# A decoder layer on one core: unsplit fp32 projections, ranks for pairs of sequences, 35 expert tiles, a tail with its order written out

## The chip, the cores and the metric

The kernel runs on one core of a Trainium2 chip. The metric is the device time of one execution in microseconds (us), lower is better. A core has TensorE (PE), VectorE (DVE), ScalarE (ACT), GpSimd (POOL) and SyncE (SP); each runs its own list of instructions in order, and they wait for each other through semaphores. SBUF is the on-chip memory of 128 partitions, PSUM the eight banks of 128 x 512 fp32 that TensorE writes.

## The reference

All in fp32, for x of 16 sequences of 128 tokens by 256:

```python
x = _layernorm(x + _L0_attn_ref(x, ...), axis=-1)
x = _layernorm(x + _L0_xattn_ref(x, ctx_2048, mask_SxS2_bc0, mask_BxS2_bk0, ...), axis=-1)
x = _layernorm(x + _L0_ffn_ref(x, ...), axis=-1)
```

The first is causal attention with 16 heads over low-rank latents: q = rmsnorm(x wq_a) wq_b, with a rotated part of 64 and a plain part of 128; keys and values from a latent of 64 and one rotated key of 64. The second is attention to a context with 32 query heads of 8 in 8 groups, a mask and biases. The third is

```python
top_vals, top_idx = jax.lax.top_k(x_flat @ w_router, TOP_K)      # 2 of 8 experts
probs = jax.nn.softmax(top_vals, axis=-1)
h = jnp.square(jax.nn.relu(jnp.einsum('nc,ecd->ned', x_flat, w_fc)))
y = jnp.einsum('ned,edc->nec', h, w_proj)
out = jnp.einsum('nec,ne->nc', y, w_tok)
```

## The kernel before, in words

**Set-up.** Weights of the first attention are folded (key part into the query weights, value part into wo, giving `VO`). To multiply in the fast format `fp32r`, an fp32 operand is split into a high part (a rounding copy on ScalarE, names in h) and a low part (a subtraction on VectorE or GpSimd, names in l), and a product is three matmuls: high x high, high x low, low x high (`split_matmul`, L639). So are treated the latents' weights `wah`, `wal`, the cross-attention's `xwh`, `xwl`, and x, x1, the context and the attention output (`xTh`/`xTl`, `xch`/`xcl`, `OTxh`/`OTxl`), the last ones for each sequence. Matmuls on plain fp32 tiles, as the scores and the output `VO` product, appear in the trace as two records each.

**The loop.** `pipeline` runs `step(j)` for j from -2 to B+4 on every engine, with B = 16. Each `step` is an order written by hand: a list of small functions for sequences j+2, j+1, j, j-1, j-2 and j-3, which stand at different stages, so that one step does the work of one sequence in all. The first attention (`mla_`) goes in four chunks of 4 heads: query (bank qb), rotation of its first 64 columns (two products on VectorE, L1366 and L1370, a sum on GpSimd, L1840), transposition, copy to `QT` (L1379), scores (bank sa), mask and maximum on VectorE, subtraction on GpSimd (L1845), exp on ScalarE, transposition, values (bank ob), norm, then the output product and the layer norm that gives x1 (`mla_norm`, L1421). The cross-attention (`xat_`) does the same in eight chunks of 4 heads for 128 keys: score (L767), mask (L1463), maximum (L1466), GpSimd's subtraction (L1851), exp, transposition, copy, values (bank xo). Bank mb serves all small products of it and of the routing.

**Routing.** `route_top` takes the two best experts of each token, `route_hot` makes a 0/1 row of them (L1521, L1523), `route_count` counts on TensorE how many tokens ahead chose the same expert, `route_rank` adds the running base, `route_slots` picks a token's two places (L1544, one instruction per choice), and `route_scatter` writes token numbers to these places in HBM by indirect DMAs of GpSimd (L1896), two per sequence. Sequences 0 to 11 (`NA` = 12) go this sparse way; the last `TC` = 4 are computed densely, with every expert.

**The end.** At step 15 (`tables_at`) VectorE builds the tables of tiles (`tables`), SP loads the scattered numbers, and the eight expert projection weights are split (`wpj_split`: ScalarE high, VectorE and GpSimd low). From step 16 on, `early_rounds` puts the tile rounds between the other work: 31 tiles of 128 tokens (`NT`), each gathered by GpSimd (L1907), transposed, multiplied with its expert's first weight (`tile_hidden`), squared (L1611), transposed, multiplied again (`tile_project`) and stored. Then the dense part (`hidden`, `project`, `accumulate`, 4 sequences as 512 columns) runs over eight experts, and beside each, `beside(e)`, the rows of one or two sparse sequences: two gathers of y (L1979), sum with weights, norm, store.

Of the kernel before, what the change touches and what calls it, by code (L numbers as in the profile page):

```python
# [47 lines left out]
TC = 4  # L48
# [11 lines left out]
def decoder_layer(nc, io):  # L60
    with ExitStack() as ctx:
# [29 lines left out]
        wah = sb("wah", [128, KT_D, 320], F32R)  # L91
        wal = sb("wal", [128, KT_D, 320], F32R)
# [28 lines left out]
        h2h = sb("h2h", [128, 2, KT_D, 512], F32R)  # L121
        h2l = sb("h2l", [128, 2, KT_D, 512], F32R)
# [4 lines left out]
        xwh = sb("xwh", [128, KT_D, 640], F32R)  # L127
        xwl = sb("xwl", [128, KT_D, 640], F32R)
# [10 lines left out]
        xTh = sb("xTh", [128, KT_D, 128], F32R)  # L139
        xTl = sb("xTl", [128, KT_D, 128], F32R)  # L140
# [33 lines left out]
        xch = sb("xch", [128, 4, 128], F32R)  # L174
        xcl = sb("xcl", [128, 4, 128], F32R)
# [17 lines left out]
        OTxh = sb("OTxh", [128, KT_D, 128], F32R)  # L193
        OTxl = sb("OTxl", [128, KT_D, 128], F32R)
# [29 lines left out]
        wa = loaded("wa", [128, KT_D, 320])  # L224
        xw = loaded("xw", [128, KT_D, 640])
        setup_only.close()

        x2T = sb("x2T", [128, KT_D, TC * 128])
# [3 lines left out]
        topi = sb("topi", [128, E], U32)  # L232
        topf = sb("topf", [128, B, 2])
        oh = sb("oh", [128, E])
        ohs = sb("ohs", [128, E], BF16)
        slots = sb("slots", [128, E])
# [28 lines left out]
        x2c = OTa[:].rearrange("p (t h) c -> p t (h c)", t=TC)  # L265
# [36 lines left out]
        a_xs = sem("a_xs")  # L302
# [33 lines left out]
        w_xs = sem("w_xs")  # L336
# [25 lines left out]
        w_oT = sem("w_oT")  # L362
# [21 lines left out]
        r_u = sem("r_u")  # L384
        d_id = sem("d_id")
# [26 lines left out]
        f_ld = sem("f_ld")  # L412
        f_hi = sem("f_hi")
        f_lo = sem("f_lo")
        f_v = sem("f_v")
        f_p2 = sem("f_p2")
# [27 lines left out]
        def pipeline(eng, step):  # L444

            for j in range(-2, B + 5):
                step(j)

# [4 lines left out]
        def tables_at(j):  # L453

            return j == TABLES_AT

        def wpj_at(j, n):

            return [n] if j == TABLES_AT and n < E else []

        def early_rounds(j, n):

            r = (j - EARLY_FROM) * EARLY_K + n - 2
            return [r] if j >= EARLY_FROM and r < LAST_EARLY else []

        def later_rounds():

            return range(LAST_EARLY, NT + 2)

        def beside(e):  # L470

            return range(e * NA // E, (e + 1) * NA // E)
# [12 lines left out]
        def _(sp):  # L485
# [42 lines left out]
            def step(j):  # L528

                if tables_at(j): load_table()  # L530
                if there(j + 2): load_xT(j + 2)
# [1534 lines left out]
```

## Time and profile before

| | |
|---|---|
| median of 3 runs | 849.18 us (847.7 to 852.0) |
| the profiled execution's own time | 853.93 us |
| its span, first to last instruction | 852.1 us |
| TensorE matmul busy | 729.3 us, 86% |
| TensorE weight load busy | 631.6 us, 74% |
| VectorE busy | 671.3 us, 79% |
| GpSimd busy | 457.6 us, 54% |
| ScalarE busy | 423.6 us, 50% |
| mean granted TensorE clock | 0.948 of full |
| chain that ended last | DVE 41%, PE 33%, issue 15%, ACT 4%, POOL 3%, DMA 2% |

Busy time is a sum over the span; where one engine is the limit in a stage, its share in that stage is what counts. The chain is followed back from the last instruction to what released it, and "issue" is time in it in which an engine waited for nothing that the profile shows. Records of matmuls overlap, as they are pipelined; the distance between two starts says how long one keeps the engine.

### The profile page before, as it was taken

What the parts mean: (1) busy time and instruction counts of PE and PEld (TensorE: products, weight loads), DVE (VectorE), ACT (ScalarE), POOL (GpSimd) and SP (SyncE); (2) the same over time, 40 slices, a digit from 0 to 9 for tenths busy, and PEclk for the clock granted to TensorE, in tenths of its full rate; (3) what the DMA queues carried; (4) which work ended last, traced back from release to release, by engine and by line L of the source; (5) the groups of instructions that cost most, each with busy time, mean ns of one, the idle gap of its engine ahead of it and who ended that gap; (6) DMA issues with size and microseconds to landing.
All of it is one profiled execution on the core that took longest, in us unless ns stands there. A gap on an engine that the chain in (4) does not pass through costs nothing.

```text
span 852.1 us, 17029 instructions
## 1 busy us (share of the span) xinstructions
PE 729.3 (86%) x5628; PEld 631.6 (74%) x5628; DVE 671.3 (79%) x1610; ACT 423.6 (50%) x989; POOL 457.6 (54%) x613
## 2 busy tenths in 40 slices
PE   2748888989999999999999999999967788987981
PEld 2537777877878888787888878788866667876871
DVE  1425677889999999999999999999988555545785
ACT  0413345564646465464646546465545355655440
POOL 0024357575676756567675656757555634513661
PEclk9958999999999999999999999999979799998997
DMA  8150000002010001001010110100000122323331
GB/s 311 68 203 20 19 3 20 20 8 16 13 20 8 20 9 27 19 9 20 9 20 10 25 19 9 20 9 14 8 17 26 38 76 69 109 68 107 106 103 62
DMA packets 33556, 37.41 MB, mean 44 GB/s; under 512 B 7392, under 2 KB 30816, under 8 KB 32832
## 3 DMA queue, kind: packets, MB, share of 16 engines
q1 hardware_dynamic: 30064, 29.11, 11.5%
q0 software_dynamic: 3408, 7.23, 3.1%
q8 instruction: 48, 0.79, 0.4%
q14 instruction: 36, 0.29, 0.2%
HBM read 27.98 MB, written 8.34 MB: 43 GB/s over the span
## 4 chain that ended last, share of the span: by engine, by line
DVE 41%; PE 33%; issue 15%; ACT 4%; POOL 3%; DMA 2%; DVEq 0%; SPq 0%; POOLq 0%; ACTq 0%
DVE Px L1463 7%; PE qb L639 5%; PE ob L639 5%; DVE QT L1379 4%; PE sa L639 4%; PE mb L639 4%; PE sa L682 3%; DVE xTl L1340 2%; DVE slotj L1544 2%; PE sx L777 2%; DVE Pa L1384 2%; DVE rcos L1370 2%; DVE mxx L1466 1%; DVE PTa L1732 1%; PE ob L703 1%
## 5 line engine op out<-in xcount | busy, mean ns | idle before, releaser
L1851 POOL TENSOR_TENSOR Px<-Px,mxx 128x512 f32<-128x512 f32 x128 | 133.0, 1045 | 70.0 <-DVE mxx L1466 69.7
L1123 ACT ACTIVATE Px<-Px 128x512 f32<-128x512 f32 x128 | 80.6, 631 | 53.9 <-POOL Px L1851 53.7
L1131 ACT ACTIVATE PTx<-sx 128x512 f32<-128x512 f32 x128 | 76.1, 595 | 55.8 <-PE sx L777 55.1
L1840 POOL TENSOR_TENSOR Qs<-rcos,rsin 128x256 f32<-128x256 f32 x64 | 46.6, 728 | 89.8 <-DVE rcos L1370 89.7
L1845 POOL TENSOR_TENSOR Pa<-Pa,mxa 128x512 f32<-128x512 f32 x64 | 67.0, 1046 | 51.2 <-DVE mxa L1391 51.2
L1466 DVE TENSOR_REDUCE mxx<-Px 128x4 f32<-128x512 f32 x128 | 87.8, 686 | 4.4
L1463 DVE TENSOR_TENSOR Px<-sx,comb 128x512 f32<-128x512 f32 x128 | 87.0, 680 | 3.7 <-PE sx L767 3.4
L777 PE MATMUL sx<-ident,Px 128*128 128x128 f32 x512 | 80.0, 280 | 0.3 <-ACT PTx L1131 0.2
L682 PE MATMUL sa<-KT,QT 128*128 128x128 f32 x512 | 70.6, 282 | 3.0 <-ACT PTa L1089 2.0
L703 PEld LDWEIGHTS ob<-kv,PTa 128*128 128x128 f32 x512 | 64.7, 195 | 6.7 <-issue 2.8
L682 PEld LDWEIGHTS sa<-KT,QT 128*128 128x128 f32 x512 | 65.7, 197 | 5.4 <-DVE QT L1379 3.3
L767 PE MATMUL sx<-KX,QX 128*128 128x512 f32 x128 | 59.7, 466 | 11.3 <-DVE Px L1463 10.2
L703 PE MATMUL ob<-kv,PTa 128*128 128x65 f32 x512 | 67.7, 276 | 1.6 <-ACT PTa L1089 1.4
L777 PEld LDWEIGHTS sx<-ident,Px 128*128 128x128 f32 x512 | 61.4, 145 | 5.2 <-issue 3.8
L639 PE MATMUL ob<-VO,OTa 128*128 128x256 f32 x256 | 58.0, 380 | 0.0
L1077 ACT ACTIVATE Qs<-qb 128x256 f32<-128x256 f32 x64 | 24.5, 383 | 62.4 <-PE qb L639 59.4
L639 PEld LDWEIGHTS ob<-VO,OTa 128*128 128x128 f32 x256 | 47.4, 190 | 6.1 <-ACT OTa L1093 0.2
L1611 DVE TENSOR_TENSOR hs<-sa,hre 128x256 f32<-128x256 f32 x31 | 13.1, 422 | 48.1 <-ACT hre L1160 41.1
L1379 DVE COPY QT<-qb 128x512 f32<-128x512 f32 x64 | 43.6, 681 | 7.5 <-PE qb L671 7.4
L671 PE MATMUL qb<-ident,Qs 128*128 128x128 f32 x256 | 40.7, 282 | 10.0 <-POOL Qs L1840 9.9
L1391 DVE TENSOR_REDUCE mxa<-Pa 128x4 f32<-128x512 f32 x64 | 43.9, 685 | 6.5
L1384 DVE TENSOR_TENSOR Pa<-sa,causal 128x512 f32<-128x512 f32 x64 | 43.3, 677 | 3.4 <-PE sa L682 3.4
(292 smaller groups left out, 2159.2 us busy)
## 6 DMA issues: line engine op xcount, KB each, us to landing
stage<-in_wqnT SPq DMA_DIRECT2D x1, 2048.0 KB, 11.2
stage<-in_wo SPq DMA_DIRECT2D x1, 2048.0 KB, 13.1
xT<-in_xT SPq DMA_DIRECT2D x16, 128.0 KB
stage<-in_wfc SPq DMA_DIRECT2D x1, 2048.0 KB, 7.8
stage<-in_wpj SPq DMA_DIRECT2D x1, 2048.0 KB, 12.1
x_res<-in_x SPq DMA_DIRECT2D x16, 128.0 KB
ctxT<-in_ctxT SPq DMA_DIRECT2D x16, 128.0 KB
x_hbm<-x SPq DMA_DIRECT2D x16, 128.0 KB, 3.0
```

Of the source, the lines that this page charges most:

```text
L639: last = pe.matmul(out, w, m, start=(k == 0), stop=(k == len(terms) - 1))
L682: last = pe.matmul(bank[:, j * 128:(j + 1) * 128], QT[:, j * 128:(j + 1) * 128], KT[:], start=True, stop=True)
L703: last = pe.matmul(ob[:, j * 65:(j + 1) * 65], PTa[:, n % 2, j * 128:(j + 1) * 128], kv[:], start=True, stop=True)
L777: last = pe.transpose(sx[1][:, j * 128:(j + 1) * 128], Px[:, n % NPX, j * 128:(j + 1) * 128], ident[:])
L1123: act.activation(Px[:, n % NPX, :], Px[:, n % NPX, :], ACT.Exp, scale=XAT_SCALE).then_inc(b_ex, 1)
L1131: act.activation(PTx[:, n % 2, :], sx[1][:], ACT.Copy).then_inc(b_pT, 1)
L1379: dve.tensor_copy(QT[:], qb[:]).then_inc(v_qT, 1)
L1384: dve.tensor_tensor(masked, sa[n % 2][:].rearrange("p (h s) -> p h s", h=HC), causal[:].unsqueeze(1).to_broadcast([128, HC, 128]), ALU.add ...
L1463: dve.tensor_tensor(masked, sx[0][:].rearrange("p (h s) -> p h s", h=HC), comb[:].unsqueeze(1).to_broadcast([128, HC, 128]), ALU.add).then ...
L1466: dve.tensor_reduce(mxx[:, n, :], masked, AX.X, ALU.max).then_inc(w_mx, 1)
L1845: gp.tensor_tensor(scores, scores, mxa[:].unsqueeze(2).to_broadcast([128, HC, 128]), ALU.subtract)\
L1851: gp.tensor_tensor(scores, scores, mxx[:, n, :].unsqueeze(2).to_broadcast([128, HC, 128]), ALU.subtract)\
```

## The change

1. **No parts for four products.** `wah`/`wal`, `xwh`/`xwl`, `xTh`/`xTl`, `xch`/`xcl`, `OTxh`/`OTxl` and the functions that made them (`mla_split`, `xat_split_ctx`, `xat_split_x` as a split, `xat_out_lo`) go. Latents, cross-attention projections and its output multiply fp32 tiles `xT`, `x1T`, `ctxT`, `OTx` with `wa` and `xw`, two matmuls in place of six. `xat_x_take` copies x1's transpose (ScalarE).
2. **Ranks for two sequences at once** (`BATCH` = 2), after every odd one: casts on ScalarE (`route_cast`, `route_slots_cast`), one comparison for both sequences and choices, up to eight small counting matmuls, the product that picks the places on GpSimd (`route_pick`) and its sum on VectorE; four scatters in a row.
3. **Fourteen sparse sequences, two dense:** `TC` = 2, `NA` = 14, `NT` = 35. The dense part has 256 columns in place of 512 and uses banks qb and ob in turn; the square for its low part is made on GpSimd (`expert_square`).
4. **Orders.** Every `step` has a new order; `pipeline` ends with step 15, and what follows stands written out per engine. The weight split (`wpj_split`), the tables and the tiles are no longer inside the loop's steps: tiles begin after the last cross-attention, rows 0 to 2 stand beside the dense part and most rows behind it. In the loop, SP's `load_xT(j + 2)` moves behind `store_x2(j - 3)`, the latents of a sequence move one step earlier, and its fourth query and third scores too.

```diff
-TC = 4
+TC = 2
...
             def mla_latents(i):
-                have(pe, a_xs, i, 2, 2)
+                have(pe, d_x, i, 16, 16)
                 freed(pe, a_oT, i, NCA, 1)
-                terms = []
-                for k in range(KT_D):
-                    terms += [(xTh[:, k, :], wah[:, k, :]), (xTh[:, k, :], wal[:, k, :]), (xTl[:, k, :], wah[:, k, :])]
-                split_matmul(ob[:, 0:320], terms).then_inc(p_a, 1)
+                split_matmul(ob[:, 0:320], [(xT[:, k, :], wa[:, k, :]) for k in range(KT_D)]).then_inc(p_a, 1)
...
             def xat_qkv(i):
-                have(pe, b_xs, i, 2, 2)
-                have(pe, w_xs, i, 2, 2)
-                for lo, hi, t0 in ((0, 256, 0), (256, 384, 2)):
...
+                have(pe, b_xs, i, 1, 1)
+                have(pe, d_c, i, 16, 16)
+                split_matmul(mb[:, 0:256], [(x1T[:, k, :], xw[:, k, 0:256]) for k in range(KT_D)])
+                split_matmul(mb[:, 256:384], [(ctxT[:, k, :], xw[:, k, 256:384]) for k in range(KT_D)]).then_inc(q_qkv, 1)
...
             def xat_project(i):
                 have(pe, b_oT, i, 1, 1)
-                have(pe, w_oT, i, 1, 1)
...
+                split_matmul(mb[:, 0:D], [(OTx[:, k, :], xw[:, k, 384:640]) for k in range(KT_D)]).then_inc(q_y, 1)
...
-                    dve.tensor_scalar(oh[:], eidx[:], topf[:, i, 0:1], None, ALU.is_equal).then_inc(r_oh, 1)
...
+                    dve.tensor_tensor(ohp[:, 0:n], eidx[:].unsqueeze(1).unsqueeze(1).to_broadcast([128, n, TOPK, E]),
+                                     topf[:, i + 1 - n:i + 1, :].unsqueeze(3).to_broadcast([128, n, TOPK, E]),
+                                     ALU.is_equal).then_inc(r_oh, 1)
...
+                    gp.tensor_tensor(slotp[:, 0:n], ohp[:, 0:n],
+                                     slots[:, 0:n, :].unsqueeze(2).to_broadcast([128, n, TOPK, E]), ALU.mult).then_inc(r_pr, 1)
...
+                    dve.tensor_reduce(slotf[:, i + 1 - n:i + 1, :], slotp[:, 0:n], AX.X, ALU.add).then_inc(r_sl, 1)
...
+            def token_ids():
+                pe.wait_ge(t_tab, 2)
+                pe.wait_ge(a_pT, B * NCA)
+                pe.matmul(sa[0][:, 0:NT], idf, pick, start=True, stop=True).then_inc(t_ids, 1)
...
-            for j in range(-2, B + 5):
+            for j in range(-2, B):
                 step(j)
```

On VectorE, behind the sixth maximum of a step, the picking of places. Before (`slotj` is its scratch, `slotu` the places as integers):

```order
L1463 TENSOR_TENSOR Px<-sx,comb 128x512
L1466 TENSOR_REDUCE mxx<-Px 128x4
L1544 SCALAR_TENSOR_TENSOR slotj,slotf<-eidx,topf,slots 128x8 x2
L1547 CAST slotu<-slotf 128x2
L1463 TENSOR_TENSOR Px<-sx,comb 128x512
L1466 TENSOR_REDUCE mxx<-Px 128x4
L1425 TENSOR_TENSOR xcl<-ctxT,xch 128x256
```

Now, in every second step:

```order
L1865 TENSOR_TENSOR Px<-sx,comb 128x512
L1868 TENSOR_REDUCE mxx<-Px 128x4
L1939 TENSOR_REDUCE slotf<-slotp 128x4
L1865 TENSOR_TENSOR Px<-sx,comb 128x512
L1868 TENSOR_REDUCE mxx<-Px 128x4
L1790 COPY QT<-qb 128x512
```

Two selections and a cast are gone; one sum over GpSimd's product is left.

On GpSimd, the scatters of the token numbers in the loop. Before:

```order
L1881 TENSOR_TENSOR vx<-qkv,zero 128x8x8
L1832 TENSOR_TENSOR kv<-kvn,zero 128x64
L1851 TENSOR_TENSOR Px<-Px,mxx 128x512
L1845 TENSOR_TENSOR Pa<-Pa,mxa 128x512
L1896 DMA ids_hbm<-tok,slotu 16384x1 x2
L1851 TENSOR_TENSOR Px<-Px,mxx 128x512 x3
```

Now:

```order
L2419 TENSOR_TENSOR Px<-Px,mxx 128x512 x2
L2408 TENSOR_TENSOR Qs<-rcos,rsin 128x4x64
L2419 TENSOR_TENSOR Px<-Px,mxx 128x512
L2476 DMA ids_hbm<-tok,slotu 16384x1 x4
L2419 TENSOR_TENSOR Px<-Px,mxx 128x512
L2413 TENSOR_TENSOR Pa<-Pa,mxa 128x512
L2375 TENSOR_TENSOR ve<-mv,ln_eps 128x1
```

The four scatters stand in one piece, ahead of a chunk of the cross-attention, the first attention's subtraction (L2413) and the root for x1 (L2375).

On TensorE, the end of the last cross-attention (`L996` forms the token numbers from the tables, `L962` is the first tile's transposition):

```order
L798 MATMUL sx<-ident,Px 128x128 x4
L808 MATMUL xo<-PTx,vx 32x128 x4
L798 MATMUL sx<-ident,Px 128x128 x4
L996 MATMUL sa<-hsq 128x35
L808 MATMUL xo<-PTx,vx 32x128 x8
L822 MATMUL mb<-ident,OxT 128x128 x4
L828 MATMUL mb<-ident,Ox 128x128 x2
L668 MATMUL mb<-xw,OTx 128x256 x2
L840 MATMUL mb<-ident,x 128x128 x2
L962 MATMUL sa<-ident,xg 128x128 x2
```

And before, where the token numbers are formed (L843), in step 15:

```order
L703 MATMUL ob<-kv,PTa 128x65 x4
L767 MATMUL sx<-KX,QX 128x512
L689 MATMUL sa<-ident,Pa 128x128 x4
L777 MATMUL sx<-ident,Px 128x128 x4
L843 MATMUL mb<-hsq 128x31
L710 MATMUL ob<-ident,Oa 128x128 x2
L767 MATMUL sx<-KX,QX 128x512
L703 MATMUL ob<-kv,PTa 128x65 x4
```

Before, tiles and cross-attention alternated behind the loop, and the matmul that forms the token numbers stood beside the first attention's chunks (L689, L703); now it stands ahead of the last two value chunks, and the first tile behind the last x2's transposition.

## Rows read from the trace of the kernel before

**Rows 1.** Windows: stretch, length, busy PE PEld DVE ACT POOL, PEclk, DMA, GB/s.
```profile
279.04:316.27 37.23, 35.43 (x299) 30.79 (x298) 35.94 (x85) 20.92 (x49) 23.81 (x34) 1.00 0.07 16
628.70:633.30 4.60, 0.02 (x1) 0.00 (x0) 4.31 (x20) 0.00 (x0) 1.53 (x2) 0.60 0.00 0
```

**Rows 2.** Timeline of DVE, x1 of sequences 0, 3, 13, 15: start, length, instruction.
```profile
97.07 0.40 DVE L1421 TENSOR_SCALAR x<-r,mv,rs 128x256 f32<-128x256 f32 x1
...
210.94 1.02 DVE L1421 TENSOR_SCALAR x<-r,mv,rs 128x256 f32<-128x256 f32 x1
...
583.26 1.02 DVE L1421 TENSOR_SCALAR x<-r,mv,rs 128x256 f32<-128x256 f32 x1
...
662.81 1.02 DVE L1421 TENSOR_SCALAR x<-r,mv,rs 128x256 f32<-128x256 f32 x1
```

**Rows 3.** The same view in one step of the loop.
```profile
278.96 1.84 DVE L1340 TENSOR_TENSOR xTl<-xT,xTh 128x256 fp32r<-128x256 f32 x1
280.72 0.68 DVE L1463 TENSOR_TENSOR Px<-sx,comb 128x512 f32<-128x512 f32 x1
...
301.28 0.16 DVE L1516 CAST topf<-topi 128x2 f32<-128x2 uint32 x1
...
302.69 0.42 DVE L1366 TENSOR_TENSOR rsin<-qb,sine 128x256 f32<-128x256 f32 x1
...
311.32 0.55 DVE L1544 SCALAR_TENSOR_TENSOR slotj<-eidx,topf,slots 128x8 f32<-128x8 f32 x1
...
312.99 0.69 DVE L1463 TENSOR_TENSOR Px<-sx,comb 128x512 f32<-128x512 f32 x1
```

**Rows 4.** Timeline of POOL at the start of that step.
```profile
278.46 2.04 POOL L1851 TENSOR_TENSOR Px<-Px,mxx 128x512 f32<-128x512 f32 x2
```

**Rows 5.** Groups by line and shape: count, busy us, mean ns, idle before.
```profile
L1851 POOL TENSOR_TENSOR Px<-Px,mxx 128x512 f32<-128x512 f32 x128 | 133.0, 1045 | 70.0 <-DVE mxx L1466 69.7
...
L1486 DVE TENSOR_TENSOR OTxl<-mb,OTxh 128x256 fp32r<-128x256 f32 x16 | 6.6, 414 | 0.0
...
L1902 POOL TENSOR_TENSOR wpjl<-stage,wpjh 128x512 fp32r<-128x512 f32 x4 | 5.1, 1272 | 3.4 <-ACT wpjh L1152 3.4
```

**Rows 6.** Timeline of PE: first latents, the step's parts, a dense expert's projection.
```profile
41.78 0.38 PE L639 MATMUL ob<-wah,xTh 128*128 128x320 f32 x1 [3.26 <-DVE xTl L1340]
...
290.02 0.39 PE L639 MATMUL ob<-wah,xTh 128*128 128x320 f32 x1
...
292.62 0.64 PE L787 MATMUL xo<-PTx,vx 128*32 128x128 f32 x16
...
785.60 0.28 PE L639 MATMUL qb<-wpjh,h2h 128*128 128x256 f32 x1
...
788.44 0.40 PE L639 MATMUL sa<-x2Th,wfch 128*128 128x512 f32 x1
```

**Rows 7.** Chain that ended last: start, length, what (x: records).
```profile
37.82 1.40 DVE xwl L1314
...
161.71 3.46 PE ob L639 x16
```

**Rows 8.** Timeline of POOL in the last stage, row gathers and a root.
```profile
778.79 1.00 POOL L1979 DMA_INDIRECT Px<-y_hbm,posu  x1 [5.91 <-DVE posu L1602]
...
781.36 0.95 POOL L1979 DMA_INDIRECT Px<-y_hbm,posu  x1 [0.30 <-issue]
...
799.98 0.83 POOL L1809 TENSOR_TENSOR rsc<-vec,mhalf 128x1 f32<-128x1 f32 x1
```

**Rows 9.** Timeline of DVE, the square of two tiles that follow each other.
```profile
743.21 0.42 DVE L1611 TENSOR_TENSOR hs<-sa,hre 128x256 f32<-128x256 f32 x1 [1.14 <-ACT hre L1160]
...
745.34 0.42 DVE L1611 TENSOR_TENSOR hs<-sa,hre 128x256 f32<-128x256 f32 x1 [1.04 <-ACT hre L1160]
```

**Rows 10.** Timeline of PE, one tile round from hidden to hidden.
```profile
759.38 0.58 PE L639 MATMUL sa<-wfch,xth 128*128 x1 [0.44 <-issue]
...
762.85 0.28 PE L639 MATMUL sa<-wfch,xth 128*128 x1
```

More of the change, by code:

```diff
@@ new lines, in route_count @@
+                    counted(before, 0, 0, 0, 1, True, False)
+                    counted(every, 0, 0, 1, n + 1, False, False)
+                    counted(every, 0, 1, 1, n + 1, False, False)
+                    for s in range(1, n):
+                        counted(before, s, 0, s, s + 1, False, False)
+                        counted(every, s, 0, s + 1, n + 1, False, False)
+                        counted(every, s, 1, s + 1, n + 1, False, False)
+                    for s in range(n):
+                        last = counted(before, s, 1, s, s + 1, False, True)
@@ L923, in step @@
-                for r in early_rounds(j, 15): tile_round(r)
-                if there(j + 1): mla_query_T(j + 1, 2)
+                if there(j - 2): xat_project(j - 2)
+                if there(j + 1): mla_scores(j + 1, 2)
+                if there(j + 2): mla_latents(j + 2)
             expert_of = {}
@@ new lines, in _ @@
+            xat_probs_T(15, 6)
+            xat_values(15, 5)
+            xat_probs_T(15, 7)
+            token_ids()
+            xat_values(15, 6)
+            xat_values(15, 7)
+            xat_unfold(15)
+            xat_out_T(15)
+            xat_project(15)
+            route_T(15)
+            tile_T(0)
+            route_logits(15)
+            tile_T(1)
+            tile_hidden(0)
+            tile_T(2)
+            tile_hidden(1)
+            tile_T(3)
+            tile_hidden_T(0)
+            tile_hidden(2)
@@ new lines, in _ @@
+            tile_project(32)
+            hidden(0, 0)
+            tile_hidden_T(34)
+            tile_project(33)
+            hidden(0, 1)
+            tile_project(34)
+            hidden(0, 2)
+            project(0, 0)
+            project(0, 1)
+            hidden(0, 3)
+            hidden(0, 4)
+            project(0, 2)
+            project(0, 3)
+            hidden(0, 5)
+            project(0, 4)
+            hidden(0, 6)
+            hidden(0, 7)
+            project(0, 5)
+            project(0, 6)
@@ L1030, in _ @@
+            project(0, 7)
         @block.scalar
@@ L1730, in accumulate @@
                     if e > 0:
[L1731 to L1738 removed]
+                        dve.wait_ge(f_ac, 2 * (u - 1) + t + 1)
@@ L1796, in _ @@
-            row_norm(NA - 1)
-            norm_stats()
-            norm()
+            mla_norm(15)
+            xat_max(14, 5)
+            xat_norm(13)
+            xat_max(14, 6)
+            xat_bias(15)
+            xat_max(14, 7)
+            xat_mask(15)
+            wpj_split(1)
+            route_top(13)
+            wpj_split(3)
+            xat_keys(15, 0)
+            xat_keys(15, 1)
+            route_hot(13)
+            wpj_split(5)
+            wpj_split(7)
+            xat_max(15, 0)
@@ new lines, in _ @@
+            xat_norm(15)
+            tile_low(0)
+            route_top(15)
+            split(0)
+            tile_low(1)
+            gaps(0)
+            gaps(1)
+            tile_square(0)
+            shares(0)
+            tile_low(2)
+            shares(1)
+            tile_square(1)
+            tile_low(3)
+            tile_hidden_low(0)
+            weights()
+            tile_square(2)
+            tile_low(4)
+            tile_hidden_low(1)
+            tile_square(3)
+            tile_low(5)
```

1692 lines of the change are left out of this document (1131 added, 561 removed).

## The prediction

> **What bounds the kernel now.** I read the windows by stage first, then the starts of one instruction that occurs once per sequence, then one step engine by engine, then the chain of waits, and last the end of the program.
>
> Between 279.04 and 316.27 us one whole step of the loop lies: 37.23 us, with VectorE busy 35.94, TensorE 35.43, GpSimd 23.81 and ScalarE 20.92, at the full granted clock [rows 1]. The normalised x1 of sequences 0, 3, 13 and 15 starts at 97.07, 210.94, 583.26 and 662.81 us [rows 2]: ten steps of 37.23 us, three early ones of 38.0 on average, and two late ones with 79.55 together. After x1 of sequence 15 the program runs another 189.3 us.
>
> In the step VectorE never waits: each instruction starts about 0.08 us before the one ahead of it is recorded as ended. So the cost of a VectorE instruction is the distance to the next start. It is 1.76 us for the low part of xT, 1.41 us for the three instructions from topf to the next rotation, and 1.67 us for the two slot selections and the cast [rows 3]. GpSimd's two subtractions started at 278.46 and lasted 2.04 us, and the low part ends 0.3 us after them [rows 4]; a subtraction of its shape from PSUM takes 0.414 [rows 5]. TensorE's own work in the step is less: take out its waits for VectorE, GpSimd and ScalarE and the groups at their usual distances add up to about 34.7 us (an estimate; the step has some 2.5 us of such gaps). VectorE is the bound, TensorE is 2.5 us behind it.
>
> **The loop, part by part.** *VectorE, removed per step:* xTl 1.76; three more low parts (context, x1, OTx) at 0.414 less the overlap of 0.08, 1.0; one-hot work 1.41; selection and cast 1.67. That is 5.8 us [rows 3, 5]. (The two short additions of the ranks are halved as well; I leave that out.) *Added per two steps:* one comparison of 32 columns and one reduction. The trace has no such pair in the loop. The nearest rows are topf's cast, 0.16, and the second selection with GpSimd in its way, near 1.0 by half of the 1.67 and more [rows 3]: 0.3 to 2.0 for both. I take 0.8, nearer the low end because the comparison is short once it starts, so 0.4 per step. VectorE: 37.2 - 5.8 + 0.4 = 31.8 us.
>
> *TensorE:* six parts of 320 columns, six of 256 and six of 128 take 290.02 to 292.62, 2.60 us, and the six of the output projection about 0.80 [rows 6]; the 0.80 is an estimate, six parts at the 0.118 that a 256-wide part takes in the dense stage (24 in 2.84 us) and 0.09 for the start. In their place come fp32 products. VO's sixteen records of 256 columns (eight fp32 products) take 3.46 us, 0.2165 each [rows 7]; scaled by columns, two products each of 320, 256 and 128 take 1.08 + 0.87 + 0.43 = 2.38, and the output projection 0.87. So 3.40 becomes 3.25: TensorE stays at 34.7 us, with up to 0.1 for eight small counting products per two steps.
>
> The Trainium skill ("FP8 and Floating Point Precision", TensorE Precision Notes) has true fp32 as four passes; three parts are three. By passes alone this change costs TensorE time. The trace agrees for wide operands, 0.433 us against 0.118 for one part of 256 columns [rows 6, 7]; rival 2 prices it.
>
> *ScalarE* loses two copies and gains two casts per two steps, at 21 of 37 us busy. *GpSimd* gains one small product; its scatters come four in a row every second step instead of two in each. One takes 1.28 us from issue to issue, if scatters go as the gathers of the end do (two in 2.57) [rows 8], so GpSimd is away 5.1 us at once, ahead of a probability chunk, of the first subtraction of the next sequence, and of mla_norm, on which the next x1 waits. It has over 10 us of slack per step, so I cost it not as work but as jitter. SP: load_xT moves behind x2's store, and is needed only at the end of the step; cover over 20 us, so nothing. If that cover went, mla_latents would be late by one landing.
>
> TensorE is late next. A loop whose order is fixed reaches the bound less well when two engines are near it (31.8 and 34.7), so I take 35.3; the ends are 34.7 and 37.2 (the order leaves what it finds).
>
> *Start:* latents(0) waits 3.26 us for xTl at 41.78, and xwl's 1.40 before it goes too [rows 6, 7], as do ScalarE's copies of the weights. Gain 0 to 4.7; I take 4.6. x1(0) at 92, with 0.5 for rounding.
>
> *Early steps:* 113.9 us for three, with the expert weights' low parts in them. The TensorE work of these steps is smaller and the parts are the same; 35 each, 105 (100 to 112).
>
> *Steps 3 to 14:* eleven of 35.3, 388.
>
> *Step 14 to 15:* before, 13 to 15 took 79.55, since ScalarE, VectorE and GpSimd split eight expert weights there and VectorE built the tables [rows 1, 2]. All that moves behind x1(15), and the matmuls of a next sequence are missing. The chain of the last four chunks with the projection is some 17 us; I take 27.
>
> x1(15): 92 + 105 + 388 + 27 = 612, against 662.8.
>
> **The tail.** *To the first tile, 41 us.* GpSimd must do twelve subtractions at 1.05, four weight parts at 1.27 [rows 5], four scatters at 1.28 [rows 8] and, by an estimate from the loop's durations, 5 us of small ones: 27.7 us. VectorE's list up to the last maximum comes to 25 us in the same way. So the last maximum ends near +26.5. Behind it stands the table work, 4.60 us [rows 1], which TensorE awaits in token_ids ahead of the last two value chunks; then fold, unfold, norm, projection, x2 and its transpose. From the last maximum to that transpose I estimate 13.2 us. 40, and one more for a slower clock in this thin stretch.
>
> *Tiles, 76 us.* All 35 rounds now run alone. Undisturbed rounds before are 2.13 us apart [rows 9]; 34 of them are 72.4, and 3.6 for filling and the splits among the first. Gathers take 1.28 of 2.13 us on GpSimd and are hidden; rings of four (gathers) and three (stores) leave 6 us for landings.
>
> *Two dense sequences, 33.5 us from the last tile_hidden.* An expert now is 24 products of 256 columns: 2.84 us [rows 6], 22.7 for eight. The last tile steps are woven in (4 us). GpSimd now squares (16 at some 0.73, the price of its 256-column operations) and issues four row gathers at 2.57 between; that delays project(6) and (7) by about 3 us, and sums and norm take 3.8.
>
> *Rows, 44.5 us.* Rows 4 to 13 come when the dense part is over: GpSimd issues two gathers per row, 2.57 us, and the root, about 1.2 (0.83 is its longer half) [rows 8]. Ten gathers 25.7, ten roots 12, then landing, three more roots, norm and store 6.8. VectorE's 2.1 per row is hidden by that. Before, most rows ran beside the dense part.
>
> Sum: 612 + 41 + 76 + 33.5 + 44.5 = 807 us of span. The profiled execution took 853.93 with a span of 852.1, so 808.8 by its own clock, 5.3% below it. It is the slowest of those shown, 0.56% over the median of 849.18; scaled by that, **804 us**. A difference under about 0.5% can't be told from none in this kernel.
>
> **Rivals.**
> 1. *The loop keeps its 37.2 us.* The four scatters in a row, or a ring of waits through the query bank (query, copy, rotation, sum, transposition, copy; I estimate 5.2 us a turn, four turns, plus queueing), hold it there. For it: the ring needs 21 us bare and passes five queues each turn. Against: the order spreads the turns. Eleven steps at +1.9 and the early ones at +1: 828.
> 2. *fp32 costs its passes.* Were the parts replaced priced at the 0.118 us of a 256-wide part in a long row, three are 0.354 against 0.433 for fp32 [rows 6, 7]; over all widths TensorE's step grows by 0.6 us instead of shrinking by 0.15. Sixteen steps at 0.75: 816. Against: the 18 parts took 2.60 us [rows 6], not the 2.0 that this price gives.
> 3. *The tail is shorter.* If GpSimd does much of its list before x1(15), and the roots run at 0.85, x1(15) to the first tile takes 33 and rows 38: 790.
> 4. *Slower: the clock falls in the tile stage.* After a gap in the rounds, 759.38 to 762.85 holds one round in 3.47 us, nearly twice the 1.9 us that its twelve parts at 0.118 and four transposes need at full rate (an estimate): most of it ran at the lower of the two levels, 1.2 instead of 2.4 GHz [rows 10]. Were all rounds and the dense part so, 35 x 1.34 + 23 = 70 us: 874. It decides from about 2.9 us per round on, with the dense part slowed too. Against: matmuls fill 1.9 of 2.13 us, and the stretches around ran at the higher level; before, the gap came from cross-attention in between, which is gone. The Trainium skill ("TensorE: Matmul & The Clock Gate", Part 1) ties the rate to how busy the array has been, and these rows, which follow a gap, agree.
>
> **How the numbers follow.** Forecast 0.58; rival 1 0.15; rival 2 0.08; rival 3 0.10; rival 4 0.06; several together 0.03. The range runs from 784 (loop at 34.7, early steps 100, and part of rival 3) to 834 (rival 1 with 5 us more in the tail). Faster is the forecast with rivals 1 to 3, 0.91, less 0.02 for rival 1 with a tail 20 us longer than taken: 0.89. The same gets that 0.02 and a third of the mixtures, 0.03; slower gets rival 4 and the other mixtures, 0.08.
>
> **What would show it.** Right: x1 starts 35 to 35.6 apart, VectorE idle about a tenth of a step on TensorE, no 1.8 us subtraction; x1(15) near 612; tile squares 2.1 to 2.2 apart; two-gather distances of 3.4 to 4 us per row at the end. Wrong: steps above 36.5, TensorE waiting for GpSimd behind the four scatters; tile rounds above 2.5; or a first tile later than 50 us after x1(15).

## The result, and the profile after it

The changed kernel takes 843.87 us (median of nine runs, 841.1 to 846.2), the kernel before 851.08 us on the same chip (nine runs, 847.7 to 853.0). The ratio is 0.991, 95% interval 0.990 to 0.993: faster by 0.9%, where 5.3% was forecast. 843.87 lies outside the range of 784 to 834.

From the page of the changed kernel: the busy time by engine, and the granted clock in 40 equal slices of the span (in tenths of the full rate):

```profile
span 842.0 us, 16684 instructions
PE 710.8 (84%) x5500; PEld 608.5 (72%) x5500; DVE 606.0 (72%) x1454; ACT 410.9 (49%) x971; POOL 477.0 (57%) x652
...
PEclk9959999999998999999999999989998759999855
```

The normalised x1 (L1832 now) starts at these times, which answer to [rows 2]:

| | x1(0) | x1(3) | x1(14) | x1(15) | first tile square | last tile square | end |
|---|---|---|---|---|---|---|---|
| forecast | 92 | 197 | 585 | 612 | 653 | 729 | 807 |
| changed kernel | 96.38 | 196.80 | 603.45 | 632.53 | 686.32 | 762.11 | 842.0 |
| gap to the forecast, new in this stretch | +4.4 | -4.6 | +18.6 | +2.1 | +12.8 | -0.2 | +1.9 |

Up to x1(3) the sum holds to 0.2 us, though by two misses that cancel, 4.4 and -4.6. Two stretches carry the miss: the loop from step 3 to 14, 18.6 us, and the way from x1(15) to the first tile, 12.8 us.

**The loop.** The eleven steps take 34.73, 40.41, 36.38, 39.19, 34.77, 37.60, 34.73, 39.09, 34.75, 40.25 and 34.75 us. Every second one, from the first that scatters, is long; the 36.38 behind the first long one holds a stall of another kind (last section). Two neighbours, by the windows view (busy time of each engine, then the granted clock, 1.00 being the full rate, the DMA share and GB/s), as [rows 1] show the step before:

```profile
382.28:419.88 37.60, 34.54 (x296) 29.89 (x290) 30.85 (x73) 20.79 (x49) 25.86 (x37) 1.00 0.06 15
419.88:454.61 34.73, 34.53 (x304) 30.16 (x298) 31.07 (x75) 20.86 (x49) 21.78 (x32) 1.00 0.06 17
```

TensorE works 34.5 us in both. VectorE is down from 35.94 to 31. The whole 2.87 us between them is time in which TensorE waits, at one place. GpSimd's rows there (start, duration, line, operation, and in brackets the idle time before it and what ended it):

```profile
402.47 1.07 POOL L2476 DMA_INDIRECT ids_hbm<-tok,slotu  x1 [0.89 <-ACT slotu L1368]
403.85 0.96 POOL L2476 DMA_INDIRECT ids_hbm<-tok,slotu  x1 [0.31 <-issue]
405.11 0.96 POOL L2476 DMA_INDIRECT ids_hbm<-tok,slotu  x1 [0.30 <-issue]
406.38 0.96 POOL L2476 DMA_INDIRECT ids_hbm<-tok,slotu  x1 [0.30 <-issue]
407.36 1.05 POOL L2419 TENSOR_TENSOR Px<-Px,mxx 128x512 f32<-128x512 f32 x1
408.36 1.04 POOL L2413 TENSOR_TENSOR Pa<-Pa,mxa 128x512 f32<-128x512 f32 x1
```

and what follows from the last of them on ScalarE and TensorE:

```profile
409.43 0.63 ACT L1294 ACTIVATE Pa<-Pa 128x512 f32<-128x512 f32 x1 [5.94 <-POOL Pa L2413]
410.12 0.66 PE L715 MATMUL sa<-ident,Pa 128*128 128x128 f32 x4 [2.85 <-ACT Pa L1294]
```

Four scatters, 4.9 us from the first start to the subtraction behind them; the causal subtraction Pa of the next sequence starts at 408.36; its exponential waited 5.94 us, and TensorE, whose queue has the transpose next, 2.85. There are five such waits in the eleven steps (2.85, 2.86 or 3.03 us).

The other four such steps are 1.5 to 2.8 us longer still, with the same wait (3.03 us in the first, 2.85 or 2.86 in the others). There the granted clock fell, as in these windows around the wait that ended at 259.53:

```profile
257.80:258.80 1.00, 0.00 (x0) 0.00 (x0) 0.00 (x0) 0.00 (x0) 1.00 (x3) 0.92 0.00 0
258.80:259.80 1.00, 0.27 (x2) 0.27 (x2) 0.02 (x1) 0.90 (x2) 0.92 (x4) 0.50 0.00 0
...
263.80:264.80 1.00, 1.00 (x7) 1.00 (x6) 0.00 (x0) 0.00 (x0) 0.01 (x1) 0.50 0.00 0
264.80:265.80 1.00, 1.00 (x8) 1.00 (x7) 0.39 (x1) 0.00 (x0) 0.00 (x0) 0.67 0.00 0
265.80:266.80 1.00, 1.00 (x10) 0.99 (x10) 0.93 (x4) 0.00 (x1) 0.00 (x0) 1.00 0.00 0
```

TensorE idles, the grant goes from 1.00 to 0.50 (from 2.4 to 1.2 GHz) and stays there while TensorE is already full of work again. Waits of the same 2.85 us did not all end alike. Behind the one that ended at 336.15 the clock fell; behind the one that ended at 410.12, in the step of 37.60 us above, it stayed at 1.00:

```profile
338.00:339.00 1.00, 1.00 (x6) 1.00 (x6) 0.48 (x1) 0.14 (x1) 1.00 (x3) 0.50 0.00 0
...
412.00:413.00 1.00, 1.00 (x11) 1.00 (x11) 0.44 (x1) 0.01 (x1) 1.00 (x3) 1.00 0.11 16
```

The Trainium skill ("TensorE: Matmul & The Clock Gate", Part 1) ties the rate to how busy the array has been; the fall behind an idle stretch agrees with that; that one of two equal waits was followed by no fall is shown here, not explained.

**To the first tile.** It took 53.8 us in place of 41. The last four scatters of the program, and the reading of the slot table by SP that waits for them, and then the rows of the kernel before for the same, two scatters and the reading:

```profile
653.07 1.06 POOL L2476 DMA_INDIRECT ids_hbm<-tok,slotu  x1 [0.17 <-issue]
...
656.96 0.95 POOL L2476 DMA_INDIRECT ids_hbm<-tok,slotu  x1 [0.30 <-issue]
...
667.80 0.32 SPq L526 DMA_DIRECT2D hsq<-ids_hbm  x1
669.99 0.24 DVE L1976 TENSOR_SCALAR hsq<-row,own 128x35 f32<-128x35 f32 x1 [2.95 <-DMA hsq<-ids_hbm]
```

```profile
611.49 1.04 POOL L1896 DMA_INDIRECT ids_hbm<-tok,slotu  x1 [0.52 <-DVE slotu L1547]
612.84 0.97 POOL L1896 DMA_INDIRECT ids_hbm<-tok,slotu  x1 [0.30 <-issue]
...
618.52 0.33 SPq L564 DMA_DIRECT2D hsq<-ids_hbm  x1
```

14.73 us from the issue of the first scatter to the reading, against 7.03 before, where moreover nobody waited. And the clock was low in two pieces of this passage, from 640.9 to 647.8 and again from 661.3 until the fourth tile:

```profile
661.30:692.00 30.70, 21.96 (x113) 15.73 (x105) 15.92 (x63) 10.31 (x26) 12.41 (x15) 0.50 0.19 54
```

### The profile page after: what moved, and what is told of

Same layout as the page of the kernel before. It is cut to its first block, busy times and chain, and to the rows that moved or that the text cites. A ratio compares the mean times of both kernels' runs of the same rounds, so it can differ in the third digit from the quotient of the medians.

```text
span 842.0 us, 16684 instructions
## 1 busy us (share of the span) xinstructions
PE 710.8 (84%) x5500; PEld 608.5 (72%) x5500; DVE 606.0 (72%) x1454; ACT 410.9 (49%) x971; POOL 477.0 (57%) x652
## 4 chain that ended last, share of the span: by engine, by line
PE 57%; DVE 14%; POOL 10%; issue 10%; ACT 4%; DMA 3%; another core or an unknown queue 0%; SPq 0%; POOLq 0%; DVEq 0%; ACTq 0%
PE qb L668 6%; PE ob L668 6%; PE sa L708 5%; PE sa L668 5%; PE ob L729 5%; PE sx L798 5%; PE mb L668 3%; PE xo L808 3%; PE qb L697 3%; PE sa L715 3%; PE sx L788 3%; POOL Px L2535 3%; POOL ids_hbm L2476 2%; PE mb L776 2%; PE ob L736 2%
## 5 line engine op out<-in xcount | busy, mean ns | idle before, releaser
L2413 POOL TENSOR_TENSOR Pa<-Pa,mxa 128x512 f32<-128x512 f32 x64 | 66.6, 1041 | 87.2 <-DVE mxa L1802 87.2
L1294 ACT ACTIVATE Pa<-Pa 128x512 f32<-128x512 f32 x64 | 40.4, 632 | 71.8 <-POOL Pa L2413 71.8
L708 PE MATMUL sa<-KT,QT 128*128 128x128 f32 x512 | 74.1, 291 | 0.8 <-DVE QT L1790 0.8
L708 PEld LDWEIGHTS sa<-KT,QT 128*128 128x128 f32 x512 | 69.0, 204 | 5.4 <-issue 3.1
L729 PE MATMUL ob<-kv,PTa 128*128 128x65 f32 x512 | 65.1, 270 | 1.1 <-ACT OTa L1306 1.1
L2491 POOL DMA_INDIRECT xg<-x_hbm,ids x35 | 33.3, 952 | 48.7 <-PE sa L962 40.2
L715 PE MATMUL sa<-ident,Pa 128*128 128x128 f32 x256 | 40.3, 282 | 16.5 <-ACT Pa L1294 16.4
L1777 DVE TENSOR_TENSOR rsin<-qb,sine 128x256 f32<-128x256 f32 x64 | 26.9, 420 | 32.6 <-ACT Qs L1290 32.4
L1302 ACT ACTIVATE PTa<-sa 128x512 f32<-128x512 f32 x64 | 38.1, 596 | 22.0 <-PE sa L715 21.2
## 6 DMA issues: line engine op xcount, KB each, us to landing
stage<-in_wo SPq DMA_DIRECT2D x1, 2048.0 KB, 13.2
```

Of the source, the lines that this page charges most:

```text
L708: last = pe.matmul(bank[:, j * 128:(j + 1) * 128], QT[:, j * 128:(j + 1) * 128], KT[:], start=True, stop=True)
L715: last = pe.transpose(sa[n % 2][:, j * 128:(j + 1) * 128], Pa[:, n % 2, j * 128:(j + 1) * 128], ident[:])
L729: last = pe.matmul(ob[:, j * 65:(j + 1) * 65], PTa[:, n % 2, j * 128:(j + 1) * 128], kv[:], start=True, stop=True)
L2413: gp.tensor_tensor(scores, scores, mxa[:].unsqueeze(2).to_broadcast([128, HC, 128]), ALU.subtract)\
```

## The experiments

Theory after this reading: a row of software DMAs on GpSimd is not jitter; in the loop it holds the causal subtraction behind it, and at the end its landing holds the table. Rival theory: the loop is held by a ring of waits or by two engines near their bound, and the scatters only coincide with it. Twelve kernels ran. "Before" is the kernel before, timed beside them (851.9 to 852.7 us).

**e1_spread: the scatters apart**

```diff
 xat_less_max(j - 1, 0)
-route_scatter(j - 4)
+route_scatter(j - 4, 0)          # one of the four
 xat_less_max(j - 1, 1)
 mla_less_max(j + 1, 0)
+route_scatter(j - 4, 1)
 mla_norm(j)
 ...
 xat_less_max(j - 1, 2)
+route_scatter(j - 4, 2)
+route_scatter(j - 4, 3)
 mla_less_max(j + 1, 1)
```

> The changed kernel, with the four scatters of a pair still issued in one step, but at four places of GpSimd's order instead of one: the first where all four stood, one ahead of mla_norm, two behind the third subtraction of xat. Theory A (four in a row hold GpSimd for 5.1 us, the causal subtraction behind them is late, TensorE waits 3 us for it, and in some steps the clock falls after that wait): the steps with scatters become like the others, 34.7 to 35.2 us; x1(15) near 610 instead of 632.5, the whole kernel near 821 us (817 to 826). Theory B (the loop is held by the ring of waits through the query bank or by two engines near the bound, and the scatters only fall together with it): steps still average 36.5 or more, 838 to 844 us.

Measured: 822.3 us, ratio 0.964 (0.962 to 0.967) to before, against 0.991 for the change as made. The eleven steps take 381.5 us together, 34.50 to 35.27 each, the waits of 2.85 are gone and the clock reads 1.00 over the whole loop; x1(15) at 608.82. Here is a step with four scatters in it, 34.51 us long where the changed kernel took 37.60:

```profile
371.32:405.83 34.51, 34.31 (x296) 29.97 (x290) 30.84 (x72) 20.94 (x49) 26.00 (x37) 1.00 0.07 17
```

Same work, same count of instructions, three places for one (the expectation says four, but the last two scatters stand together): 2.6%. Theory A holds, and to the size. Behind the loop this kernel still issues four in a row, 22.83 us behind x1(15) where the changed kernel did it at 20.54, and its first tile comes 57.9 us behind x1(15) in place of 53.8, so the tail gives some of the gain back.

**e3_first_choice: two in a row** (`for a in range(TOPK)` becomes `range(1)`, and SP waits for half the count)

> The changed kernel, scattering only each token's first choice, so two scatters in a row where four were; the second choices' slots are left out of the table, all other work stays. Theory A (the row of scatters is what holds the loop): two take 2.5 us of GpSimd, against 1.5 us of idle time just behind them, so the steps with scatters take 35 to 36 us, x1(15) comes at 609 to 618. Theory B (it is another limit): steps average 36.5 or more. For the landing: if it goes by the number of scatters in the queue, the table is read 5 to 7 us behind the last one; if it is a fixed time, 10 to 11 us.

Measured: steps of 35.06 to 35.25 with scatters and 34.74 without, x1(15) at 610.04: two in a row cost 0.3 to 0.5 us where four cost 2.87 and the clock on top. The reading follows 6.2 us behind the last scatter. One run, 813.6 us. This trace, unlike the others, also has the landing of each of its 14 scatters, counted from its own issue:

```profile
DMA to landing us min/median/max: 4.5/6.5/11.6
```

Each of its rows has two scatters, and still the landing differs by 7 us within the one kernel.

**e4_before_four: four in a row in the kernel before**

```diff
-if sparse(i):
+if sparse(i) and i % 2:
     have(gp, r_u, i, 1, 1)
...
-    for a in range(2):
-        gp.indirect_dma_start(ids_hbm, bass.IndirectOffsetOnAxis(slotu[:, i, a:a + 1], 0), ...
+    for s in range(i - 1, i + 1):
+        for a in range(2):
+            gp.indirect_dma_start(ids_hbm, bass.IndirectOffsetOnAxis(slotu[:, s, a:a + 1], 0), ...
```

> The kernel before, with one edit: the scatters of two sequences stand together, four in a row in every second step, in place of two in each. Theory A (a row of four makes the work behind it on GpSimd late whatever the rest of the step is): every second step grows from 37.2 to 39 or more, five or six of them, 860 to 875 us in all. Theory B (in a step with VectorE as its bound and over 10 us of idle GpSimd the row is absorbed): within 3 us of the kernel before.

Measured: 868.0 us, ratio 1.018 (1.015 to 1.021). So the row costs there too, but not as theory A had it, though the total lies in its range. The two undisturbed pairs of steps take 75.6 us (38.19 + 37.40) against 74.46 before, 1.1 us for a row, some 7 us in all. Another 12 are in two steps of 45.35 and 40.89 us, in which ScalarE and VectorE stood 3.4 to 6.3 us with nothing in the trace that they wait for (see the last section), and the part behind x1(15) is 4.3 us shorter than before. How much of the 1.8% such stalls are in the timed runs can't be told.

**e10_row_elsewhere: the row at GpSimd's longest idle time**

```diff
-route_scatter(j - 4)              # behind xat_less_max(j - 1, 0)
 ...
 xat_less_max(j - 1, 2)
+route_scatter(j - 4)
 mla_less_max(j + 1, 1)
```

> The changed kernel, with all four scatters still in a row, moved behind the third subtraction of xat, where GpSimd idles 2.9 us in a step without scatters (in place of 0.5 and 0.9 us where they stood). Theory A (a row costs its 5.1 us less the idle time just behind it): TensorE's wait falls from 3 us to about 1 or 2, steps with scatters take 36 to 37, the clock stays up, x1(15) near 617 to 621. Theory B (what counts is how late the work behind is for the ring of the next sequence, wherever the row stands): steps of 38 or more as before.

Measured, in one run: 852.2 us, x1(15) at 637.88. The rows now start 6.6 to 6.8 us ahead of an x1. The stretches from x1 to x1 in which they stand take 35.5 us and not 34.7, and the stretches behind them 37.05 to 42.27. TensorE's wait behind a row is 1.3 to 1.5 us in place of 2.85, as theory A said. The rest did not follow theory A: the clock fell in four of the five long stretches, and in four of them ScalarE or VectorE stood for 2.6 to 5.5 us with nothing in the trace that they wait for (last section). The one stretch without such a stall takes 37.05. So this run mixes the row with something else, and its total doesn't decide between the theories. What it does show is that a row at the longest idle time of GpSimd still isn't free: 0.8 us where it stands, and a wait of TensorE behind it.

**e12_more_vector and e14_in_the_waits: is VectorE's slack real?** Both add, to e1_spread, three additions of 512 columns per step (the code is shortened here).

```diff
+def extra(n):
+    if n > 0: dve.wait_ge(x_sp, n)
+    dve.tensor_tensor(spare, causal x 4, causal x 4, ALU.add).then_inc(x_sp, 1)
```

e12 calls it at a quarter, at half and at three quarters of VectorE's list, e14 ahead of `mla_norm_stats(j)`, `mla_rotate_parts(j + 1, 2)` and `mla_query_T_take(j + 1, 2)`.

> The kernel with its scatters spread, and three more additions of 512 columns per step on VectorE into a tile that nobody reads, spread over its step, about 0.61 us each. Theory A (the loop is TensorE's at 34.6 us, VectorE has 31.1 of work and 3.5 to spare): steps grow by at most 0.6 us, 34.6 to 35.2, the whole by under 9 us, below 832. Theory B (VectorE is on the path of the ring although it idles, so that what it saved is what the change gained): steps grow by 1.2 to 1.8 us, to 35.8 to 36.4, 841 to 850 in all.

> The same three additions per step on VectorE that nobody reads as in the run before, but each put where VectorE waited in the kernel with spread scatters: ahead of mla_norm_stats (0.6 to 0.8 us of waiting), of the third mla_rotate_parts (0.4) and of the third copy of the queries (0.7). Theory A (VectorE's slack is real, but 1.7 us in these three places and none elsewhere): steps of 34.6 to 35.1, the whole below 831 us. Theory B (any work on VectorE lengthens the loop, wherever it stands): steps near 36.2 again, 845 to 852 us.

Measured: e12 849.8 us, steps of 36.1 to 36.5 and one of 37.4; e14 831.2 us, steps of 35.1 to 35.4. A step of e1_spread, of e12 and of e14 (the windows view, all three with the same TensorE work):

```profile
405.83:440.56 34.73, 34.53 (x304) 30.15 (x298) 31.08 (x75) 20.89 (x49) 21.82 (x32) 1.00 0.07 17
```

```profile
424.54:460.87 36.33, 34.81 (x303) 30.15 (x298) 33.43 (x77) 20.97 (x49) 22.57 (x32) 1.00 0.07 16
```

```profile
411.34:446.59 35.25, 34.87 (x304) 30.20 (x295) 33.06 (x77) 20.87 (x50) 22.61 (x32) 1.00 0.06 17
```

The additions cost more than the 0.61 us each that the expectation took. From start to next start the three take 2.65 us in e12, since the third, which runs beside a subtraction of GpSimd, takes 1.48 in every step, and 2.3 to 2.8 in e14:

```profile
440.40 1.04 POOL L2430 TENSOR_TENSOR Px<-Px,mxx 128x512 f32<-128x512 f32 x1 [2.21 <-DVE mxx L1870]
440.44 1.55 DVE L2022 TENSOR_TENSOR spare<-causal 128x512 f32<-128x512 f32 x1
```

Of that added work e12 shows 1.6 us in the step, e14 0.5. A busy share of 31 of 34.7 does not mean 3.6 us to spare: VectorE's waits in 371.32 to 405.83 of e1_spread come to 2.4 us, 1.7 of them at those three places. Put there, most of the work vanishes; a few instructions away more than half of it lengthens the step. So e12 speaks for theory B and e14 for A: slack has places.

**e2_sp_order: what the reading waited for** (`store_x2(14)` ahead of `load_table()` on SP)

> The changed kernel, with the store of x2(14) ahead of the reading of the slot table on SP, nothing else. It tells what the table's reading waited for, 10.8 us behind the issue of the last scatter. Theory A (the four scatters land late): the store goes near 661.5, the reading still near 667.8. Theory B (SP itself is held, by its instructions or by something ahead in its queue): both stay near 667.8. Either way the time is within 2 us of the changed kernel's.

```profile
659.99 0.32 SPq L505 DMA_DIRECT2D x_hbm<-x  x1
667.87 0.32 SPq L526 DMA_DIRECT2D hsq<-ids_hbm  x1
```

SP was free: its store went at 659.99 and the reading still at 667.87, 12.5 us behind the last scatter. The scatters land late. 843.2 us, as the changed kernel.

**e9_one_in_tail: one scatter behind the loop**

```diff
-route_scatter(13)
+route_scatter(13, 1)              # the first of its four
```

> The changed kernel, but of the last pair of sequences only one of the four scatters is issued behind the loop (the slots of the other three are left out of the table). It measures the landing again. Theory A (each scatter takes its turn in the queue, 3.5 to 4.1 us each counted from the issue of the first: 14.7 for four, 7.0 to 7.6 for two): the table is read 3.5 to 5 us behind the issue of this one, and the first tile comes about 10 us earlier, 832 to 836 us in all. Theory B (a fixed time from the last, or it waits for something else on GpSimd): 7 us or more behind it.

```profile
658.59 1.06 POOL L2478 DMA_INDIRECT ids_hbm<-tok,slotu  x1 [0.17 <-issue]
...
663.24 0.32 SPq L526 DMA_DIRECT2D hsq<-ids_hbm  x1
```

From the first issue to the reading: 4.65 us for one, 7.03 and 7.55 for two (the kernel before, e3), 14.7 to 16.4 for four (the changed kernel and ten others). At this place it grows with the number, 3.5 to 4.1 us for each of two or four; the landings in e3 say that it isn't a fixed price. The time was 844.4, not 832 to 836. The reading came 10 us sooner, but the first tile only 5: 48.6 us behind x1(15) in place of 53.8, and in that 5 are the issues of three scatters too. This run lost the same again at another place, a step of 42.39 us with a stall of 5.5 us (last section).

**e7_late_splits: what stands ahead of the last scatters** (on e1_spread; GpSimd's `wpj_split` 0, 2, 4, 6 behind `xat_keep_biased(15)`; VectorE's 1 and 3 ahead of its wait for the table, 5 and 7 behind `token_ids_take()`)

> The kernel with its scatters spread, and the eight subtractions that split wpj moved behind the table work: GpSimd's four behind its last small product, VectorE's four into the wait for the slot table and behind the taking of the ids. Theory A (between x1(15) and the last scatters VectorE and GpSimd are the limit, and the splits, 5 us on each, are on the path to the scatters): the last scatter is issued 23 us behind x1(15) in place of 26.7, and the first tile comes 3 to 4 us earlier, 818 to 820 us. Theory B (that stretch is held by the ring over TensorE, ScalarE and VectorE for each probability chunk, and the splits fill gaps): the last scatter moves by under 1 us, and the time stays within 2 us of 822.

Measured: 820.6 us, ratio 0.963 (0.961 to 0.964); the first scatter 19.15 us behind x1(15) in place of 22.83, the first tile 54.0 in place of 57.9. The places moved as theory A said; the whole by 1.7 us, less than the two intervals can separate.

**e11_ids_later and e13_norm_first: the work that waits for the table** (on e7)

```diff
-token_ids()                       # TensorE's list
 xat_values(15, 6)
 xat_values(15, 7)
 xat_unfold(15)
 xat_out_T(15)
 xat_project(15)
+token_ids()
```

On VectorE, what needs the table moves behind `xat_out_norm(15)`, and `token_ids_take()` behind `xat_norm_stats(15)`.

> The kernel with its scatters spread and the splits of wpj late, and TensorE's token_ids moved from ahead of the last two value chunks of sequence 15 to behind its projection; on VectorE what needs the slot table moves behind xat_out_norm(15), and the taking of the ids behind the sums of x2(15). Theory A (the landing of the scatters, 14.7 to 16 us from the first, holds TensorE at token_ids, and the fold, projection and norm of sequence 15 queue behind it): they now run during the landing, x2(15) comes 3 to 5 us earlier, the first tile 49 to 51 us behind x1(15) in place of 54, 816 to 818 us. Theory B (the ids, their gathers and the transposes are themselves the longer chain): the first tile stays within 1 us of 54 behind x1(15), 820 to 821 us.

Measured: 823.3 us, the first tile at +57.5: neither theory, and no better than e7. GpSimd's rows say why: the root for x2(15) stands behind the first four gathers, which now waited longer for the ids.

```profile
653.50 1.20 POOL L2497 DMA_INDIRECT xg<-x_hbm,ids  x1 [8.94 <-DVE ids L1988]
655.01 0.96 POOL L2497 DMA_INDIRECT xg<-x_hbm,ids  x1 [0.30 <-issue]
656.27 0.95 POOL L2497 DMA_INDIRECT xg<-x_hbm,ids  x1 [0.30 <-issue]
657.52 0.95 POOL L2497 DMA_INDIRECT xg<-x_hbm,ids  x1 [0.30 <-issue]
658.49 0.20 POOL L2378 TENSOR_TENSOR ve<-mv,ln_eps 128x1 f32<-128x1 f32 x1
```

The same row of four software DMAs ahead of a small thing that everybody waits for, this time of my own making. e13 puts `xat_norm(15)` ahead of `tile_gather(0)`:

> The kernel of the run with token_ids behind the projection, with one more edit: on GpSimd the root of x2(15) stands ahead of the first four gathers of the tiles, which were ahead of it, waited for the ids and then took 5.1 us in a row. Theory A (that run lost what it had won because the root queued 5 us behind the gathers' row): x2(15) comes 46 to 47 us behind x1(15) in place of 51.4, the first tile 52 to 53 us in place of 57.5, the whole 4 to 5 us shorter than that run, 817 to 820 us. Theory B (the ids and gathers now are the longest chain): the first tile stays at 55 or more.

Measured: 819.0 us, ratio 0.962 (0.960 to 0.964). x2(15) comes at +46.95 as forecast; the first tile at +56.3, as theory B had it: the ids, their gathers and two transposes are now the longest chain. The total lies in theory A's range, but 819.0, 820.6 and 822.3 us (e13, e7, e1) overlap in their intervals, so none of the three can be put ahead of the others; all three beat both kernels.

**e6_spread_pairs: the roots of two rows at once** (on e1_spread; `power` on two columns, seven calls, gathers in pairs between them)

> The kernel with its scatters spread, and the roots of the rows at the end taken for two rows at once, seven pairs in place of fourteen single roots, with the gathers in pairs between them. Theory A (the last 46 us are GpSimd's: 1.27 us a gather and some 0.75 us a root): each pair saves some 0.6 us of GpSimd, 3 to 5 us, 817 to 820 us against 822.3. Theory B (the stage runs on landings and VectorE's chain, and GpSimd only fills the time): no change or slower by up to 3 us, since a norm then waits for the sums of the next row too.

Measured: 822.3 us, as e1_spread: theory B. The last stretch of both kernels in the windows view, e1_spread's first, e6's behind it:

```profile
773.00:820.80 47.80, 0.00 (x0) 0.00 (x0) 24.18 (x74) 0.00 (x0) 32.37 (x49) 0.52 0.41 124
```

```profile
773.00:820.60 47.60, 0.00 (x0) 0.00 (x0) 23.13 (x74) 0.00 (x0) 27.45 (x35) 0.52 0.41 124
```

GpSimd has 4.9 us less to do (the fifth number with a count, 32.37 and 27.45), and the stretch is as long: its gathers now wait 4.3 us for VectorE's norms (0.3 in e1_spread) and its roots longer for the sums.

## Why the prediction was wrong, point by point

- *The step that failed* is the sentence "It has over 10 us of slack per step, so I cost it not as work but as jitter", on the four scatters. The 5.1 us were priced rightly (4.9 to 5.1 measured) and the instructions behind them were even named: a probability chunk, the first subtraction of the next sequence. What wasn't done is to ask, at that place, how late the subtraction may be: in a step without scatters GpSimd waits 0.5 and 0.9 us ahead of those two, not 10. Five rows of 2.87 us make 14.4 us; with the clock that fell after four of them (8.5) and a stall of 1.6 us that is 24.5 of the 24.9 us by which the eleven steps exceed 381.7, eleven undisturbed ones. e1_spread gives 381.5 back. Against the forecast only 18.6 shows, since it had 6.3 in hand (388).
- *Rival 1* named this (the scatters in a row or a ring of waits hold the loop at 37.2) with 0.15. Its size was right, 37.0 us per step on average, but partly by luck: a third of the excess is the clock, which it didn't name. The prediction's own signs of being wrong came as well, TensorE waiting for GpSimd behind the four scatters and a first tile later than 50 us. Of its two mechanisms e1_spread shows the row; the ring isn't needed.
- *TensorE is the bound at 34.7:* right in size, 34.50 to 34.77 in every step that nothing disturbs. The added 0.6 for two engines near the bound wasn't there. VectorE's distance to it was slightly overrated: forecast 31.8 of work; with its waits in a step of e1_spread taken off, 34.5 less 2.4 is 32.1, and only at those waits was added work cheap (e12, e14).
- *fp32 against parts:* forecast 3.25 us per step, all products together. From start to the next start the trace shows 1.17 for the four records, two products, of 320 columns (346.10 to 347.27), 0.86 for the four of 256 and 0.45 for the four of 128 (starts 422.49, 423.35 and 423.80), and 0.86 again for the output projection: 3.34. That is no more than the 3.40 that the parts took (2.60, and 0.80 from 285.70 to 286.50 in the kernel before), so rival 2 fell. The Trainium skill's four passes for true fp32 ("FP8 and Floating Point Precision", TensorE Precision Notes), against one for each of the three parts, don't decide: by that count, an estimate, a part took 0.14 us and a pass 0.10 here.
- *Start and early steps:* 92 and 105 forecast, 96.4 and 100.4 measured, 196.8 together against 197. The first latents start at 36.02 in place of 41.78, so the gain at the start is there; the marker x1(0) doesn't show it, as it stands behind other work in VectorE's order (GpSimd's root for it starts at 90.57). The two misses cancel; that the sum fits to 0.2 us is luck.
- *Step 14 to 15:* 29.1 against 27.
- *To the first tile*, 53.8 against 41, the second failed step. The last maximum of sequence 15 ended 30.3 us behind x1(15) (26.5 forecast). From there to the transpose of x2(15) it took 18.1 us, not 13.2: the table's reading came late, and the clock was at 0.50, for which the forecast had 1. From that transpose to the first square it took 5.4, for which there was no term. Nor had the landing of the scatters one; with the issues of three of them it is worth 5 us (e9). How the rest of the 12.8 divides between the clock and the chain isn't shown.
- *Tiles* 75.8 against 76, *dense and rows* 79.9 against 78: right. The first two rounds took 2.77 us at the lower clock, the others 2.1 to 2.4. Rival 4 (all rounds at the lower clock) fell, as the fall ended at 692.
- *The roots* were taken as GpSimd's work in a stage that GpSimd bounds. Forecast 44.5 us for the rows, measured 47.0 (from the norm at 795.03 on); e6 shows that fewer roots give nothing, so the landings and sums count as well.

The direction was right because the parts that were costed held; the size was wrong because one part that was waved through took 23 us in the loop, with the clock that fell behind it, and one that was not on the list took up to 5 at the end.

## What to carry to other kernels

Batching work to halve its instructions also batches its place in a queue. Before pricing a moved or merged step by an engine's slack per loop, read how late the very next instruction behind it may be, at that place: here 1.4 us, where the engine idled 10. In this loop two software DMAs in a row cost 0.3 to 0.5 us where four cost 2.87 and the clock, and four spread over three places cost nothing that shows. So issue them one or two at a time, between work that others wait for, and keep a row away from a root or a subtraction on the critical path.

If a table is scattered and then read, give the landing a term of its own that grows with the number of scatters, counted from the first issue; here 4.65 us for one and 14.7 to 16.4 for four.

## What the runs showed of the hardware that was not expected

- The landing of 128-element scatters, from the first issue to the waiting read: 4.65, 7.0 to 7.6 and 14.7 to 16.4 us for one, two and four of them. In e3 a scatter landed 4.5 to 11.6 us behind its own issue. Why it takes so long, and why it differs, isn't shown.
- The same wait of TensorE, 2.85 us, was followed by a lower granted clock in some steps and not in others, and where it fell the step was 1.5 to 2.8 us longer, nearly the wait again.
- A stall without a cause in the trace, of a size that differs by run: ScalarE and often VectorE stop at the same time, and the trace puts it down to "remote" or "issue", which name no instruction of this core, as in e9_one_in_tail:

```profile
278.38 0.38 ACT L1312 ACTIVATE x1T<-mb 128x256 f32<-128x256 f32 x1 [5.50 <-remote]
278.56 0.69 DVE L1790 COPY QT<-qb 128x512 f32<-128x512 f32 x1 [4.49 <-remote]
```

  In that stretch the only transfer is one packet of the instruction queue (0.02 MB). ScalarE's wait near there was 2.2 us in the changed kernel, 5.1 in e10 and 6.3 in e4_before_four; e10 has more such stalls near 353, 431 and 577, e4 one near 416, while e3, e6, e11 to e14 and the kernel before show none in the loop of their profiles. Whether it is the loading of code wasn't tried, and stays open.
